# Unread transposes of the identity between the score matmuls of an attention layer

### What is the reference?

```python
qkv = layernorm(x) @ W_qkv + b_qkv                  # q, k, v: B, H, T, D
tq, sq = expmap0_split(q); tk, sk = expmap0_split(k)  # cosh(n), sinh(n) * u / n
neg_inner = einsum('bhie,bhje->bhij', tq, tk) - einsum('bhid,bhjd->bhij', sq, sk)
dist = arccosh(maximum(neg_inner, 1.0 + 1e-07))
scores = where(causal, -dist ** 2 / sqrt(D), -inf)
attn = softmax(scores, axis=-1) * spike_mask        # sigmoid(x @ w_sur + b_sur) > threshold
x = x + (attn @ v) @ W_out + b_out
h = silu(layernorm(x) @ wg.T) * (layernorm(x) @ wu.T)
x = x + h @ wd.T
```

### What was edited?

In both runs of scores, after certain pieces (nine in run A, seven in run B), TensorE does one fp32 transpose of the 128 x 128 identity into the last 128 columns of the PSUM bank that holds the sums, columns that nothing reads. In the first of a run in which VectorE may still have to read that bank, TensorE first waits for the normalisation of a group. The first step has none of them; the other 15 have 16 each.

```diff
+IDLE_AT = 3 * P
+WARM_A = (1, 2, 3, 4, 5, 7, 9, 10, 11)
+WARM_B = (1, 2, 3, 4, 8, 10, 11)
...
+            def keep_warm(n, bank=S0, normalised=None):
+
+                if normalised is not None:
+                    pe.wait_ge(y_norm, normalised + 1)
+                for i in range(n):
+                    mm(PS[:, bank, IDLE_AT:IDLE_AT + P], ident[:], ident[:], is_transpose=True, start=True, stop=True,
+                       skip_group_check=True)
...
                 for i in range(NP):
                     scores(g, 2 * h + 1, i, first=begin)
+                    if not begin and i in WARM_A:
+                        keep_warm(1, normalised=g - 1 if not h and i == WARM_A[0] else None)
...
                     if not begin and i in BIN_AFTER:
                         transposed(*prev(g, h)[1], BIN_AFTER.index(i))
+                    if not begin and i in WARM_B:
+                        keep_warm(1, normalised=g if h and i == WARM_B[0] else None)
```

### Where does the old version spend its time?

The page is one execution under the profiler, slowest core; times in us unless marked ns, Lnnn a source line. Parts: engine busy times, 40 slices in busy tenths (PEclk is TensorE's granted clock), DMA queues, the critical chain, the costliest instruction groups (busy, mean ns, idle before and its releaser), DMA issues.

```text
span 733.7 us, 10638 instructions
## 1 busy us (share of the span) xinstructions
PE 600.3 (82%) x3494; PEld 349.3 (48%) x3529; DVE 601.2 (82%) x1144; ACT 623.4 (85%) x507; POOL 116.6 (16%) x94
## 2 busy tenths in 40 slices
PE   4747648888889889897978888888897979869997
PEld 2423125363536454555545454535363636456574
DVE  7889997989897979788898989897989798975152
ACT  2448798999999898989799999999999999995441
POOL 4034033203020211112111111120202020311000
PEclk9975557898989897869799897989798979899999
DMA  4027240302121210203030303030303020200000
GB/s 118 0 40 162 86 104 12 81 13 59 23 66 23 51 37 24 61 15 71 14 71 14 71 14 71 14 71 14 71 14 71 0 58 1 58 1 1 1 29 29
DMA packets 15866, 31.87 MB, mean 43 GB/s; under 512 B 2656, under 2 KB 8160, under 8 KB 13792
## 3 DMA queue, kind: packets, MB, share of 16 engines
q0 software_dynamic: 2304, 16.78, 11.3%
q1 hardware_dynamic: 12496, 14.18, 7.2%
q10 hardware_dynamic: 1040, 0.58, 0.4%
HBM read 9.50 MB, written 4.19 MB: 19 GB/s over the span
## 4 chain that ended last, share of the span: by engine, by line
PE 41%; ACT 23%; issue 18%; DVE 13%; another core or an unknown queue 2%; DMA 1%; SPq 1%; DVEq 0%; ACTq 0%
PE PS L1018 14%; ACT X L502 9%; PE PS L1026 6%; DVE Z L751 6%; ACT Z L503 5%; PE PS L1042 5%; PE PS L1001 5%; ACT PT L512 4%; DVE Z L765 2%; PE PS L1053 2%; ACT Z L492 2%; PE PS L1084 2%; PE PS L1004 2%; PE PS L1095 1%
## 5 line engine op out<-in xcount | busy, mean ns | idle before, releaser
L751 DVE TENSOR_SCALAR_CACHE_REDUCE Z<-PS 128x512 f32<-128x512 f32 (+3 forms) x384 | 193.2, 554 | 45.4 <-PE PS L1004 22.7
L1018 PE MATMUL PS<-ident,Z 128*128 128x128 f32 x1152 | 190.9, 292 | 37.9 <-ACT PT L512 36.0
L512 ACT ACTIVATE PT<-PS 128x512 f32<-128x512 f32 x288 | 163.0, 602 | 36.0 <-PE PS L1026 20.7
L1018 PEld LDWEIGHTS PS<-ident,Z 128*128 128x128 f32 x1152 | 148.6, 152 | 63.9 <-ACT PT L512 41.0
L765 DVE TENSOR_TENSOR Z<-Z 128x4616 f32<-128x4616 f32 x32 | 160.2, 5007 | 1.1 <-ACT Z L492 1.1
L1001 PE MATMUL PS<-Ks,Qs 64*128 64x512 bf16 (+3 forms) x384 | 133.4, 386 | 30.6 <-DVE Z L751 20.4
L761 DVE TENSOR_TENSOR Z<-Z,X 128x2568 f32<-128x2568 f32 (+1 forms) x32 | 145.2, 4541 | 8.1 <-ACT Z L503 8.1
L1042 PE MATMUL PS<-PT,Vg 128*18 128x512 f32 (+7 forms) x768 | 122.9, 666 | 30.7 <-DVE yS L772 30.7
L492 ACT ACTIVATE Z<-Z 128x4616 f32<-128x4616 f32 x32 | 129.7, 4057 | 0.0
L502 ACT ACTIVATE X<-Z 128x4616 f32<-128x4616 f32 (+1 forms) x32 | 127.1, 3973 | 2.8 <-DVE Z L755 2.6
L503 ACT ACTIVATE Z<-Z 128x4616 f32<-128x4616 f32 (+1 forms) x32 | 126.9, 3965 | 0.0
(11 more groups left out here) (146 smaller groups left out, 365.2 us busy)
## 6 DMA issues: line engine op xcount, KB each, us to landing
Z<-X POOLq DMA_DIRECT2D x16, 1024.0 KB, 7.2
Qs<-qk_parts SPq DMA_DIRECT2D x56, 48.0 KB
Ks<-qk_parts SPq DMA_DIRECT2D x56, 48.0 KB
qk_parts<-Z SPq DMA_DIRECT2D x6, 256.0 KB, 3.7
qk_parts<-PT SPq DMA_DIRECT2D x6, 256.0 KB, 3.3
xres<-in_L_attn_x SPq DMA_DIRECT2D x4, 256.0 KB, 5.9
out<-X SPq DMA_DIRECT2D x4, 256.0 KB, 2.3
Qs<-qk_parts SPq DMA_DIRECT2D x28, 32.0 KB
```

The lines of the kernel that those rows point to most:

```text
L512: nc.scalar.activation(PT[:, u % 2, k, :], PS[:, T0 + k % NTB, :], ACT.Exp, scale=-SIGMA).then_inc(p_ready, 1)
L751: nc.vector.tensor_scalar(Z[:, u, own:own + w], PS[:, Z0 + i % NZB, 0:w], ONE_EPS, None, ALU.max, ALU.min, accum_out=Z[:, u, col:col + 1]) ...
L1018: mm(PS[:, bank, o:o + P], Z[:, u, OFF[t] + jt * P:OFF[t] + (jt + 1) * P], ident[:], is_transpose=True, start=(o == 0), stop=True, skip_gr ...
```

### What were the times without the change?

| | us |
|---|---|
| median of 3 runs | 732.27 (730.03 to 737.68) |
| profiled execution, its own time | 736.12 |
| its span | 733.7 |
| TensorE matmul busy (PE) | 600.3 (82%) |
| VectorE busy (DVE) | 601.2 (82%) |
| ScalarE busy (ACT) | 623.4 (85%) |
| mean granted TensorE clock | 0.858 |

### What happened to the run time?

Slower: a run takes 3.0% more time than it did.

The kernel with the transposes takes 753.18 us (median of 4 runs, 752.11 to 763.26) against 731.62 us before in the same comparison: a ratio of 1.0301, with a 95% interval of 1.0244 to 1.0358. It is slower, and outside the range that was given. Every ratio leaves out runs that are more than 1.5% above the fastest of the same kernel, while medians are over all runs.

A forecast was written before the change was run, and what follows sets the result against it. ScalarE was taken as the bound over most of the span, starved where TensorE's clock falls in second runs; some 10 us back less about 2 us for added work gives 8 us, hence 724 us, range 711 to 739.

The forecast's parts named there:

- The scores are paced by VectorE, so at the full clock this falls into idle time of TensorE.: Both runs of scores: VectorE sets the pace, so at the full clock the added transposes fill idle TensorE time.
- The window that it gave for a first run at the low clock: First run of scores at clock 0.50: ScalarE busy 2.00 us of 2, so a low clock there costs it nothing.
- costs 0.15 to 0.27 us: One added transpose on TensorE, from four taking 0.60 us at full and 1.06 at low clock; 2.4 to 4.2 us a pair.
- If denser work holds the clock up in more of the second runs: Second run of scores: half of ScalarE's 20.7 us idle time ended by TensorE's bins, some 10 us, comes back.
- costs next to nothing: TensorE's wait on the normalisation: it ends just ahead of the clamps, at almost no cost.
- ScalarE is then the bound.: Whole kernel with the clock held: ScalarE limits it, so not much more than 8 us can come back.
- The way to the other side: Second runs: clock still falls, some pay up to 1.9 us more; five such pairs give 742 us; slower by over 1%: 0.14.

### Why was the prediction wrong?

The forecast was 724 us, faster by 1%, and the kernel became 3% slower. A step has two runs of scores, each of twelve pieces that TensorE forms and VectorE clamps. In the second run TensorE also transposes three bins between the pieces; in every other step it starts just behind VectorE's normalisation of a group. The main cause is that TensorE's own time for the added transposes stands on the path in this second run: at the full clock it grew from 7.03 to 7.85 us, and from 6.46 to 7.87 in the steps that normalise. Over 14 whole steps the second runs grew by 17.0 us and the first runs by 11.5, and the rest of the steps gave back 13.1.

With the transposes of the second run alone the kernel took 752.27 us (746.55 and 747.29 at a clock of 0.851, 757.25 and 757.43 at 0.837 and 0.833), and with those of the first run alone 743.42. With the transposes in both runs but only in the steps that do not normalise it took 734.39, with the waits and no transposes 739.50. The kernel before took 732.67 and 733.39 beside them. Where the low clock falls has a part in these times that no run isolates: in the run of 734.39 us the low clock of the steps was 137 us in place of 152.

1. *"The scores are paced by VectorE, so at the full clock this falls into idle time of TensorE."* The prediction held that VectorE's clamps set the pace and that TensorE had time to spare. This step failed. In the second run VectorE is busy only 1.35 and 1.56 us of two windows of 2 us at the full clock (1.42 and 1.87 before), while the run grew by 0.82 us, and by 1.41 in the steps that normalise. In that run a score must wait for its bank, and then TensorE has a score, a mask, the transpose and every now and then a whole bin to do before VectorE gets its next piece. The trace of the kernel before had it: the same twelve clamps took 5.8 to 5.9 us in the first run where that was mostly at the full clock, and 7.03 and 6.46 in the second at the full clock, and there VectorE stood waiting for a score:

```profile
391.40 0.69 DVE L751 TENSOR_SCALAR_CACHE_REDUCE Z<-PS 128x512 f32<-128x512 f32 x1 [0.37 <-PE PS L1001]
...
392.65 0.69 DVE L751 TENSOR_SCALAR_CACHE_REDUCE Z<-PS 128x512 f32<-128x512 f32 x1 [0.21 <-PE PS L1001]
```

(Over the whole span, at both clocks, 42.6 of the 45.4 us of idle time ahead of the clamps ended with a score or its mask.) In the first run the step held at the full clock in the main (5.8 us in four runs, 6.31 in a fifth), but not at the low one, where the run went from about 6.0 to 7.0 us and more. The prediction had put only the second run's transposes on the path at the low clock; with those of the first run alone the kernel took 743.42 us. The window that it gave for a first run at the low clock (479 to 481 us) lies mostly behind that run, which ended at 479.84; the one before it, at 0.52, has ScalarE at 2.00 of 2 too.

2. One transpose *"costs 0.15 to 0.27 us"*. This was a quarter of the time of four in a row. Alone it is dearer: behind an unmasked score of 512 columns it is a link of 0.26 us of the chain at the full clock and 0.40 at the low one, and it parts the two scores of one row of queries. The kernel before had their weight loads together, and the mask's 0.48 us behind them; after, this is 0.85 us, so 0.37 for one transpose:

Weight loads of TensorE (PEld) in the timeline of the kernel before, start and length first:

```profile
392.23 0.11 PEld L1001 LDWEIGHTS PS<-Ks,Qs 64*128 64x128 bf16 x2 [0.21 <-DVE Z L751]
...
392.71 0.10 PEld L1004 LDWEIGHTS PS<-maskb,identb 128*128 128x128 bf16 x1 [0.37 <-issue]
```

The same place after:

```profile
401.60 0.09 PEld L1004 LDWEIGHTS PS<-Ks,Qs 64*128 64x128 bf16 x1 [0.21 <-DVE Z L754]
...
401.92 0.14 PEld L1065 LDWEIGHTS PS<-ident 128*128 128x128 f32 x1 [0.23 <-issue]
...
402.18 0.09 PEld L1004 LDWEIGHTS PS<-Ks,Qs 64*128 64x128 bf16 x1
...
402.45 0.10 PEld L1007 LDWEIGHTS PS<-maskb,identb 128*128 128x128 bf16 x1 [0.17 <-issue]
```

Behind a mask, where the next score's weights follow 0.28 us after the mask's and not 0.16, the transpose costs 0.12 us.

3. *"If denser work holds the clock up in more of the second runs"*, some 10 us come back. One transpose in each place did not hold it: the mean clock was 0.857 after 0.858, the steps spent 160 us at the low clock after 152, and six of fourteen second runs had some of it, and six had before. The low clock did move: in six of the seven steps that normalise a group (all but the first) the second runs held 31.0 us of it in place of 20.5. One such run with 3.4 us of it had taken 7.97 us before against 6.46 without, so some 4.7 of the 12.6 us that all seven steps of this kind lost may be due to where it fell, an estimate that no run isolates. Nor did it pay where the clock was held more: with the transposes doubled it was 0.903, the low clock fell to 89 us, and the kernel took 757.85 us in its one run.

4. The wait on the normalisation *"costs next to nothing"*. With the waits and no transposes the ratio was 1.0071, but in a step whose second run had 3.4 us of low clock in both kernels this run took 8.05 us against 7.96: about 0.1 us, so the step was near right for the wait by itself, and most of the ratio is not shown to be its. It costs more with a transpose behind it. At the full clock the second run of the steps that have the wait grew by 1.41 us where the other steps' grew by 0.82. In them the third clamp starts 0.73 us after the second, where it was 0.34, as the third score is issued only behind the normalisation and the transpose.

5. *"ScalarE is then the bound."* ScalarE was not the bound of the kernel after: TensorE had 65% of the chain of work that ended last, ScalarE 4%, and 61% and 8% with the transposes doubled and the clock at 0.903. In the steps without the normalisation 1.70 of 1.97 us of longer runs came back, in those with it 0.46 of 2.49 us. That ScalarE's work is what takes it up in the first kind is argued from such pairs and did not hold by itself: with the transposes in the steps of this kind alone, they took 37.1 us where the second run was at the full clock, against 36.5 in the last three such steps of the kernel before, and 38.1 to 40.1 where it was not.

6. The way to the other side was named, short transposes that do not hold the clock, but priced for five such runs at the low clock at 1.9 us, 742 us. It left out that runs at the full clock pay too, eight of the fourteen.

The Trainium skill, TensorE: Matmul & The Clock Gate, section Part 4: PE-mode transpose, says that the full clock does not engage for transposes, as they do not count as busy in the same way. The runs here do not bear this out: with twice the transposes and nothing else changed the clock rose from 0.857 to 0.903 (one run, against 0.843 to 0.859 in four). The same page's section Why this matters for your kernels advises against idle gaps to keep the clock; that more filler does this agrees with the trace of the doubled transposes, and that it is no gain here is shown by the 757.85 us.

### What carries over to other kernels?

Filler for TensorE's clock can be free only where TensorE is not the one waited for at the full clock. Look there at what ends the idle time of the consumer, and compare the stretch with one in which TensorE does nothing else (here 7.03 us against 5.8 for the same clamps). Price the filler where it will stand, alone between two matmuls that overlapped, not from a row of its kind in sequence. And judge alternate steps apart: in the profiled runs one step grew by 0.28 us and its neighbour by 2.02.

### What did the runs show of the hardware?

The granted clock did not rise in step with the filler: in the profiled runs none gave 0.858, one transpose 0.857, two 0.903. One bf16 matmul in the same places gave 0.838 there, but 0.833 to 0.864 over its four runs, so this trace does not tell what the kind of filler does to the clock. Runs of one kernel that differ in clock differ in time: with the waits alone 733.19 us at 0.859 and 741.59 at 0.847; with the bf16 matmuls 743.19 at 0.864 and 751.17 at 0.838. The low clock can settle into the same places step after step. With the bf16 matmuls, steps 8 to 13 repeated almost to the hundredth, 37.28 and 41.21 us in turn, with the low clock in the second run of each of the longer ones; step 3 of the same kind, with that run at the full clock, took 37.23.
